# Edge keys as rows by broadcast DMAs, and two edge tables in place of three

### What is the reference?

```python
# N = 384 nodes, F = 1024, E = 6144 edges, H = 16 heads of D = 64
edge_index = stack([src, dst])
h = relu(layernorm(x))
x = x + L0(h)      # graph attention, below
h = relu(layernorm(x)); x = x + L1(h)   # two GCN convolutions, 1024 -> 1500 -> 1024
h = relu(layernorm(x)); x = x + L2(h)   # two SAGE layers, 1024 -> 1024
h = relu(layernorm(x)); x = x + L3(h)   # x @ W.T + bias, W[src, dst] += edge_weight

# L0
q = x @ wq.T + bq;  k = x @ wk.T + bk;  v = x @ wv.T + bv
q2 = q @ wiq.T + biq;  k2 = k @ wik.T + bik;  v2 = v @ wiv.T + biv   # then split in heads
mask = full((N, N), -inf)
mask[src, dst] = softplus(edge_type_weights)[edge_type - 1]   # the last edge of a cell wins
mask[i, i] = where(isneginf(mask[i, i]), w[3], mask[i, i])
out = softmax(q2 @ k2.T / sqrt(D) + mask) @ v2
return out @ wo.T + bo
```

### What was edited?

The keys are written once to HBM as a list, and four broadcast DMAs bring it back as rows in all 128 partitions, each piece of 1536 keys (three units, 768 KB). The first piece is issued ahead of the clearing of the tables, the second behind it, the third and fourth among the indirect adds. TensorE's transposes of keys are gone; the comparison reads the key rows from SBUF in place of PSUM. Rows are filled for two units at a time, one unit of weights later for the first. Two tables replace three. The tiles of the masks are taken at units 1, 3 and 5 of the fifth layer in place of 2, 4 and 7.

```diff
-    CHAINS = 3
+    CHAINS = 2
+    CHUNK = 3
+    U_PAIR = 2
-        last_of = sb("last_of", [P, GU])
-        moved = sb("moved", [P, GU])
+        last_of = sb("last_of", [P, U_PAIR * GU])
+        moved = sb("moved", [P, U_PAIR * GU])
+        key_list = nc.dram_tensor("key_list", [E], F32, kind="Internal")
+        key_rows = [tmp[:, 0:CHUNK * BANK], tmp[:, CHUNK * BANK:2 * CHUNK * BANK], cells_own[:, 0:CHUNK * BANK],
+                    tmp[:, 0:CHUNK * BANK]]
+        def sums_of(u, units):
+            c = u % U_PAIR * 4 * GU
+            return ps[:, 6 + u // U_PAIR % 2, c:c + 4 * GU * units]
-        TAKE_AT = (2, 4, 7)
+        TAKE_AT = (1, 3, 5)
...
+            eng.wait_ge(ids_flat, 1)
+            eng.dma_start(key_list[:].rearrange("(g p) -> g p", p=P), stage[:, 4 * P:5 * P]).then_inc(keys_out, 16)
             eng.wait_ge(blank_up, 1)
+            def fan_keys(c):
+                keys = slice(c * CHUNK * BANK, (c + 1) * CHUNK * BANK)
+                eng.dma_start(key_rows[c], key_list[keys].partition_broadcast(P)).then_inc(keys_in[c], 16)
...
+            eng.wait_ge(keys_out, 16)
+            eng.wait_ge(t_up, KT)
+            fan_keys(0)
             eng.wait_ge(landed[1], 16 * QUADS)
             clear(0)
...
             eng.wait_ge(landed[3], 16 * QUADS)
-            for c in range(1, CHAINS):
-                clear(c)
+            clear(1)
+            fan_keys(1)
             for g in range(G):
                 c, turn = g % CHAINS, g // CHAINS
-                eng.wait_ge(rows_up, g // GU + 1)
+                eng.wait_ge(rows_up, g // (U_PAIR * GU) + 1)
+                if g == U_PAIR:
+                    fan_keys(2)
+                if g == U_PAIR * GU:
+                    eng.wait_ge(keys_read, CHUNK * GU)
+                    fan_keys(3)
...
-                    if t == 0 and c == 1:
-                        read_table(2, 2)
...
             def find_same(u):
                 if u == 0:
                     eng.wait_ge(small_read, 2)
-                eng.wait_ge(keys_up, u + 1)
+                if u % CHUNK == 0:
+                    eng.wait_ge(keys_in[u // CHUNK], 16)
+                if u >= 2:
+                    eng.wait_ge(shares_up, u - 1)
                 for j in range(GU):
                     g = GU * u + j
-                    eng.scalar_tensor_tensor(same_key[:, u % 2, j, :], ps[:, 6 + u % 2, j * P:(j + 1) * P],
+                    m = u % CHUNK * BANK + j * P
+                    eng.scalar_tensor_tensor(same_key[:, u % 2, j, :], key_rows[u // CHUNK][:, m:m + P],
                                              idx[:, 4, g:g + 1], onward[:, :], ALU.is_equal, ALU.mult,
                                              accum_out=alike[:, g:g + 1]).then_inc(keys_read, 1)
             def fill_rows(u):
-                g4 = slice(GU * u, GU * (u + 1))
-                eng.wait_ge(keys_read, GU * (u + 1))
+                g4 = slice(GU * u, GU * (u + U_PAIR))
+                eng.wait_ge(keys_read, GU * (u + U_PAIR))
...
-                eng.wait_ge(shares_up, u + 1)
-                sums = ps[:, 6 + u % 2, 0:4 * GU].rearrange("p (g a) -> p g a", a=4)
+                eng.wait_ge(shares_up, u + U_PAIR)
+                sums = sums_of(u, U_PAIR).rearrange("p (g a) -> p g a", a=4)
...
-                        if 2 <= u < U_DUPS + 2:
-                            fill_rows(u - 2)
+                        if 3 <= u < U_DUPS + 2 and u % U_PAIR:
+                            fill_rows(u - 3)
...
-            def keys(u):
-                if u >= 2:
-                    eng.wait_ge(rows_up, u - 1)
-                for j in range(GU):
-                    g = GU * u + j
-                    tr = eng.transpose(ps[:, 6 + u % 2, j * P:(j + 1) * P],
-                                       idx[:, 4, g:g + 1].to_broadcast([P, P]), ident[:, :])
-                tr.then_inc(keys_up, 1)
             def shares_of(u):
...
+                if u >= 2 * U_PAIR and u % U_PAIR == 0:
+                    eng.wait_ge(rows_up, u // U_PAIR - 1)
                 eng.wait_ge(keys_read, GU * (u + 1))
                 for j in range(GU):
-                    mm = eng.matmul(ps[:, 6 + u % 2, 4 * j:4 * j + 4], same_key[:, u % 2, j, :],
+                    mm = eng.matmul(sums_of(u, 1)[:, 4 * j:4 * j + 4], same_key[:, u % 2, j, :],
                                     shares[:, GU * u + j, :], start=True, stop=True)
...
-                        if 1 <= u <= U_DUPS:
-                            keys(u - 1)
```

More of the change, by code:

```diff
@@ L128, in gnn_stack @@
         heads_out = [tmp[:, (2 * NT + j) * N:(2 * NT + j + 1) * N] for j in range(2)]
+        key_list = nc.dram_tensor("key_list", [E], F32, kind="Internal")
+        key_rows = [tmp[:, 0:CHUNK * BANK], tmp[:, CHUNK * BANK:2 * CHUNK * BANK], cells_own[:, 0:CHUNK * BANK],
+                    tmp[:, 0:CHUNK * BANK]]
+        assert U_DUPS == CHUNK * len(key_rows) and U_DUPS % U_PAIR == 0
+        def sums_of(u, units):
+            c = u % U_PAIR * 4 * GU
+            return ps[:, 6 + u // U_PAIR % 2, c:c + 4 * GU * units]
         code = [wedge[:, 2, P + j * G:P + (j + 1) * G] for j in range(2)]
@@ L242, in gnn_stack @@
         small_read = sem("small_read")
-        keys_up = sem("keys_up")
+        keys_out = sem("keys_out")
+        keys_in = [sem(f"keys_in{c}") for c in range(U_DUPS // CHUNK)]
         keys_read = sem("keys_read")
```

### Where does the old version spend its time?

The page is one execution under the profiler, slowest core; times in us unless marked ns, Lnnn a source line. Parts: engine busy times, 40 slices in busy tenths (PEclk is TensorE's granted clock), DMA queues, the critical chain, the costliest instruction groups (busy, mean ns, idle before and its releaser), DMA issues.

```text
span 605.3 us, 9476 instructions
## 1 busy us (share of the span) xinstructions
PE 582.6 (96%) x3486; PEld 540.9 (89%) x3486; DVE 407.0 (67%) x758; ACT 271.5 (45%) x452; POOL 220.1 (36%) x253
## 2 busy tenths in 40 slices
PE   2999999999999999999999999999989999999996
PEld 1999999999999997778999999888779999888885
DVE  5999996776778668998878643433795333525455
ACT  4533325333354449998245555322364333424211
POOL 5958888875869934666001000000020000000013
PEclk9999999999999999999999999999999999999999
DMA  9997656679985792002546454534153334553002
GB/s 233 293 331 139 123 117 127 126 156 245 251 180 152 128 164 47 2 2 36 110 115 123 107 161 130 168 113 139 36 104 93 114 111 136 163 179 110 2 23 82
DMA packets 109228, 78.24 MB, mean 129 GB/s; under 512 B 46713, under 2 KB 101860, under 8 KB 109184
## 3 DMA queue, kind: packets, MB, share of 16 engines
q1 hardware_dynamic: 95872, 62.21, 38.7%
q0 software_dynamic: 13104, 15.42, 14.3%
q10 hardware_dynamic: 208, 0.03, 0.0%
HBM read 70.68 MB, written 6.96 MB: 128 GB/s over the span
## 4 chain that ended last, share of the span: by engine, by line
PE 82%; DVE 8%; ACT 5%; issue 2%; DMA 1%; SPq 0%; DVEq 0%; ACTq 0%
PE ps L1321 25%; PE ps L1322 25%; PE ps L1323 25%; ACT b_hi L720 2%; DVE b_lo L1025 2%; PE ps L1570 1%; PE ps L1585 1%; DMA x_sb<-in_x_dram 1%; DVE stats L895 1%; PE ps L1360 1%; PE ps L1640 1%; DVE x_sb L1201 1%; DVE ring_lo L891 1%; ACT tmp L713 1%; DVE b_lo L1192 1%
## 5 line engine op out<-in xcount | busy, mean ns | idle before, releaser
L1321 PE MATMUL ps<-a_hi,ring_hi 128*128 128x384 f32 (+1 forms) x352 | 118.6, 337 | 0.6 <-DVE a_lo L938 0.5
L1323 PE MATMUL ps<-a_lo,ring_hi 128*128 128x384 f32 (+1 forms) x352 | 117.8, 335 | 0.0
L1322 PE MATMUL ps<-a_hi,ring_lo 128*128 128x384 f32 (+1 forms) x352 | 117.7, 335 | 0.0
L889 DVE TENSOR_TENSOR ring_lo<-raw,ring_hi 128x1024 fp32r<-128x1024 f32 (+2 forms) x56 | 67.3, 1219 | 54.6 <-ACT ring_hi L595 54.5
L595 ACT ACTIVATE ring_hi<-raw 128x1024 fp32r<-128x1024 f32 (+2 forms) x56 | 57.5, 1047 | 57.7 <-PE ps L1323 57.7
L488 POOL DMA_INDIRECT cells<-rows,place x48 | 74.4, 1550 | 22.2 <-issue 11.8
L891 DVE TENSOR_TENSOR ring_lo<-ps,ring_hi 128x1024 fp32r<-128x1024 f32 x56 | 67.3, 1204 | 4.5 <-ACT ring_hi L600 4.4
L882 DVE STREAM_TRANSPOSE ps<-raw 128x1024 f32<-128x1024 f32 x56 | 70.0, 1251 | 0.5 <-DMA raw<-in_L_gnn_wq_dram 0.2
L1321 PEld LDWEIGHTS ps<-a_hi,ring_hi 128*128 128x128 f32 (+1 forms) x352 | 65.9, 187 | 1.2 <-issue 0.7
L1322 PE MATMUL ps<-ring_hi,d_act 128*128 128x512 f32 (+2 forms) x172 | 66.2, 385 | 0.0
L1322 PEld LDWEIGHTS ps<-a_hi,ring_lo 128*128 128x128 f32 (+1 forms) x352 | 65.9, 187 | 0.1
(11 more groups left out here) (253 smaller groups left out, 1281.1 us busy)
## 6 DMA issues: line engine op xcount, KB each, us to landing
raw<-in_L_gnn_W_dram SPq DMA_DIRECT2D x22, 512.0 KB, 3.7
raw<-in_L_gnn_W_self_dram SPq DMA_DIRECT2D x16, 512.0 KB, 4.4
raw<-in_L_gnn_W_neigh_dram SPq DMA_DIRECT2D x16, 512.0 KB, 4.2
cells<-d_act POOLq DMA_DIRECT2D x24, 192.0 KB, 6.6
raw<-in_L_gnn_wq_dram SPq DMA_DIRECT2D x32, 128.0 KB, 5.5
raw<-in_L_gnn_wiq_dram SPq DMA_DIRECT2D x32, 128.0 KB, 6.2
raw<-in_L_gnn_wk_dram SPq DMA_DIRECT2D x32, 128.0 KB, 2.7
raw<-in_L_gnn_wik_dram SPq DMA_DIRECT2D x32, 128.0 KB, 3.0
```

The lines of the kernel that those rows point to most:

```text
L889: eng.tensor_tensor(d, r, as32(h), ALU.subtract).then_inc(w_lo, 1)
L1321: eng.matmul(out_, l[0], r[0], start=first, stop=False)
L1322: eng.matmul(out_, l[1], r[0], start=False, stop=False)
L1323: return eng.matmul(out_, l[0], r[1], start=False, stop=last)
```

### How long did it take before?

| | before |
|---|---|
| Time, median of 3 (lowest to highest) | 607.46 us (606.19 to 608.7) |
| The profiled execution: its own time, its span | 607.16 us, 605.3 us |
| TensorE / VectorE / ScalarE / GpSimd busy, of the span | 96% / 67% / 45% / 36% |
| TensorE busy in 20 to 40, 60 to 80 us | 19.91, 20.00 us |
| VectorE busy in 20 to 40, 60 to 80 us | 19.64, 19.51 us |
| mean share of the 16 DMA engines in 0 to 20, 20 to 40, 60 to 80 us | 0.99, 1.06, 0.59 |
| key transposes (L1360), 48 matmuls | 7.5 us busy |
| first comparison of keys (L967) starts | 28.36 us |
| clears of the three tables issued | 14.93 to 34.6 us |
| first and last indirect add start | 34.91 and 129.62 us |

### What happened to the run time?

Run time went up by 1.0%.

The changed kernel takes 612.93 us (612.68 to 615.64, 4 runs) against 606.83 us (605.64 to 608.70, 4 runs) for the kernel before on the same chip: ratio 1.0105, 95% interval 1.0084 to 1.0126. It is 6.1 us slower. The profiled execution took 615.64 us, its span is 613.8 us; it is the longest of the four, so its shifts are somewhat larger than those of the median.

What follows compares the result with a forecast made beforehand. TensorE was taken to set the pace in the first two projection layers, VectorE nearly level; 5.4 us kept, less about 0.5 us for a late key piece, later stages moving forward whole, gave 602.6 us, range 600.4 to 606.4.

Steps and rivals of the forecast that it cites:

- The transposes leave the chain, 5.9 us, 5.4 us of it kept: First two projection layers: 12 units lose 0.49 us of key transposes each on TensorE; VectorE's pace keeps about 0.45 us each.
- The comparison costs the same from the key rows: VectorE's four comparisons per unit, 1.08 us together, were taken to cost the same from key rows as from PSUM.
- About 0.5 us for a first piece landing late: First comparison, at 28.4 us while transfers are densest: a late first key piece was to cost about 0.5 us.
- DMA volume hardly grows early, since the pieces replace a third clearing: Early transfers: key pieces take the place of clearing a third table, so DMA volume was to hardly grow.
- Adds 2.1 us apart, ending near 140 us: Indirect adds to two tables: 3.9 us landing plus some 0.3 us per pair, 2.1 us per add instead of 1.85.
- The tables are in 8 us before the kinds are asked for: Before the masks: one read stage of two falls away; kinds asked for near 162 us, some 8 us after tables are in.
- The strongest way to the other side: Adds landing in 4.6 us or more end past 155 us, VectorE stands before tables, first piece late: 611 us; slower 0.10.

### Why was the prediction wrong?

I predicted 602.6 us, range 600.4 to 606.4, and faster; it is 612.93 us, 6.1 us slower. The main cause of the outcome is the first tile of the edge tables, from which the masks are made. The tables are complete much later (the last indirect add starts at 161.28 us, before at 129.62 us), while the tile is asked for a unit of weights sooner; ScalarE stands 8.0 us and VectorE 7.3 us before it, the stop costs TensorE 4.6 us and the half clock behind it 1.6 us, 6.2 us in all in the profiled execution. With only the asking put back to units 2, 4 and 7 of the fifth layer the kernel took 608.73 us, 4.2 us of the 6.1 us less. With the first clearing of a table ahead of the first key piece, and the asking left at 1, 3 and 5, nothing was lost in the first two layers of the profiled execution, and it still took 611.84 us (median 613.02), with VectorE 6.6 us before the tile. The second cause is that a key piece comes late in the first layer, which leaves the kernel 5.4 us behind by the sixth unit of weights and eats the saving on TensorE.

- *The transposes leave the chain, 5.9 us, 5.4 us of it kept.* The mechanism is right: where nothing waits, the evictions of units 6 to 13 come 4.39 us apart, before 4.76 us, a saving of 0.37 us per unit against my 0.45. It showed only over the eight steps from unit 5 to 13, 2.8 us in all, since the units before were waiting for transfers.
- *The comparison costs the same from the key rows.* Right: 0.33 to 0.35 us each, as before, 0.27 us apart.
- *About 0.5 us for a first piece landing late.* This step failed. The first piece was in time; the second was not. GpSimd waits 6.44 us for the 24 KB key list to land, clears, and issues the second piece at 36.12 us; it lands 12.17 us later. VectorE waits 2.77 us for it and 3.8 us for weights ahead of it, and its comparison starts at 48.31 us where it started at 42.28, 6.0 us later; the 0.5 us should have been some 6.
- *DMA volume hardly grows early, since the pieces replace a third clearing.* True as a sum of bytes (14.96 MB in the first 60 us, before 14.97) and misleading as an argument. The clearing had no reader before the adds; the pieces have VectorE as a reader within 10 us. With the full pieces sent and not read, transposes kept, the early loss was 0.8 us; with the pieces cut to a twelfth and read, it was 0.4 us. So it takes both, a reader and a large transfer in the densest stretch: the second piece landed in 12.17 us whole and in 6.98 us cut to a twelfth. Reordering brought no time below that of the kernel before: second piece ahead of the second clearing 616.65 us, first clearing ahead of the first piece 613.02 us, or 610.51 us with the tiles at 2, 4 and 7 as well; each time another transfer was late.
- *Adds 2.1 us apart, ending near 140 us.* This step failed, and it decided the sign. They come 2.345 us apart: the landing is the 3.9 us that I took, but 0.8 us lie between a landing and the next add in the chain of waits, where I took 0.3, so a pair costs 4.69 us and not 4.2. And I let them start as before, where they are 11.1 us late by the sixth: the clears behind GpSimd's waits land later, and the first adds land in 7.9 us (median) in place of 4.6. With the pieces sent but not read, and rows filled as before, the sixth add was as late (62.23 us, before 51.70).
- *The tables are in 8 us before the kinds are asked for.* This step failed with the one before it. The tile was asked for at about 171 us and landed at 178.2 us, 16.9 us behind the start of the last add. In the kernel before, two tables alone cost nothing (606.22 us): the tile has slack for one delay of the adds by 16 us, not for two and an earlier asking.
- *The strongest way to the other side* was named, late adds with VectorE standing before the tables, at 611 us, with a chance of 0.10. It came out in the main: the adds ended past 155 us and VectorE stood before the tables. But its conditions were not all met. The adds landed in 3.9 us (median from 60 to 130 us) and not in 4.6 or more, and were late by the other two ways above; and the late key piece was the second, not the first. That the time is near 611 us is in part luck. The step deserved more weight: 48 adds, each 0.25 us slower than I assumed, are 12 us, more than the 8 us of slack I gave it.

Two parts stay open. With the tiles where they were the kernel still takes 608.73 us, and its trace shows the late second piece (7.0 us). No kernel here removed all late transfers with the output kept, so that the full 5.4 us of saving would then appear is not shown. It is doubtful too: where pieces cut to a twelfth took the early loss away, VectorE stood 6.9 us before the fourth piece, which waits its turn behind the adds. And the earlier asking was not tried in the kernel before by itself, so its share is known only together with the key pieces.

### What carries over to other kernels?

When work leaves the busiest engine for a DMA, it gets a reader with a deadline: look for when the transfer is issued in its engine's order and how dense transfers are then, not only for its bytes. A chain of dependent small DMAs that seems to have slack should be summed with its own start, its pace times its count, and the moment its result is asked for; two delays that are each free can together reach the critical engine. And don't ask sooner for a result in the same change that makes it later.

### What did the runs show of the hardware?

- After stops of 4.1 and 4.6 us the granted clock of TensorE was 0.50 (1.2 GHz) for some 3.4 us, so each stop cost about 1.6 us more than itself, twice in the changed kernel. The Trainium skill, "TensorE: Matmul & The Clock Gate", section "What's actually happening", has these two levels, and says that the lower is the state of an idle engine; the traces agree.
- A 24 KB store of the key list to HBM held GpSimd for 6.44 us with the DMA engines at a share of 1.14 from 14 to 18 us, longer than many a transfer of 512 KB here (3.8 us median).
- Indirect adds of 128 rows landed in 6.3 us (median) in the kernel where all went to the same 128 rows, and in 3.4 to 3.9 us where they were spread over the table; sent one behind another to two tables they came 3.6 us apart ((208.57 - 69.10) / 39) in place of 2.3.
